# Non-local block in fp32: projections for four tiles at a time, and the exponential of a tile in two parts

## The edit

- `GROUP` goes from 2 to 4: phi and g are projected for four tiles at a time. The first group has two tiles (0 and 1), and reads x from the first theta stage instead of a load of its own; that stage is then refilled only after `project(0)`.
- `theta(0, 1)` comes ahead of `project(0)`; each score step of tile 0 comes one theta strip later; `project(1)` comes after the scores of tile 1 and not within them.
- The exponential of a tile is 3072 and then 3328 columns, each with a row sum of its own; the rounding of the first 1024 columns lies between them. VectorE adds the two sums and then takes the reciprocal; it does so in step 3 ahead of `products(T - 2, 3)` and no longer behind it.
- Tile 0, as the last tile before, has its first 1024 columns rounded in two halves, and VectorE makes the second half's remainder.
- The next to last tile's columns from 3072 on are rounded into a buffer of their own, `tail_hi`.
- At the crossing the theta strips of image 1 and the outputs of image 0 are interleaved in another order.
- The last strip's final additions are made in halves, and the last store is split in two, one of them issued by ScalarE. Two bias loads go from ScalarE's queue to SyncE's.

The core of the diff:

```diff
-    GROUP = 2
-    GROUPS = B * TILES // GROUP
+    GROUP = 4
+    GROUPS = B * TILES // GROUP + 1
+    assert GROUP == 4 and TILES % GROUP == 2
...
+        row_sum = [sb(f"row_sum{i}", [P, 2]) for i in range(2)]
+        whole_sum = [sb(f"whole_sum{i}", [P, 1]) for i in range(2)]
...
+        FIRST_EXP = 3 * PAIR
+        FINE = (0, LAST)
+        HALVES = ((0, BANK), (BANK, PAIR))
 
         def pieces(U):
 
             if U == LAST:
-                return LAST_PIECES
-            return tuple((start(steps[0]), end(steps[-1])) for steps in CHUNK_STEPS)
+                return HALVES + tuple((start(j), end(j)) for j in range(1, STEPS))
+            whole = tuple((start(steps[0]), end(steps[-1])) for steps in CHUNK_STEPS)
+            return HALVES + whole[1:] if U in FINE else whole
...
+        def probs_hi_of(U, first, last):
+
+            if U == LAST - 1 and first >= TAIL_HI:
+                return tail_hi[:, first - TAIL_HI:last - TAIL_HI]
+            return probs_hi[:, first:last]
+
+        def group_of(T):
+            return (T + 2) // GROUP
+
+        def first_of(G):
+            return max(0, G * GROUP - 2)
...
+            def period(T):
+                for j in range(STEPS):
+                    if j == PROJ_AT and T + 1 <= LAST and T + 1 == first_of(group_of(T + 1)):
+                        project(group_of(T + 1))
+                    if j == RECIP_AT:
+                        invert(T - 1)
+                    products(T - 2, j)
+                    score(T, j)
+                close(T)
+
             theta(0, 0)
+            theta(0, 1)
             project(0)
             step = 0
-            for j in range(1, STRIPS):
+            for j in range(2, STRIPS):
                 theta(0, j)
-                while strips_before_step(step) <= j:
+                while strips_before_step(step) < j:
                     score(0, step)
                     step += 1
             for j in range(step, STEPS):
                 score(0, j)
             close(0)
-            for T in range(1, LAST + 3):
-                own, _, multiplies = runs(T)
-                if T == TILES:
-                    for i in range(STRIPS):
-                        theta(1, i)
-                for j in range(STEPS):
-                    if j == PROJ_AT and own and T % GROUP == GROUP - 1 and T < LAST:
-                        project((T + 1) // GROUP)
-                    if T == TILES + 2:
-                        for i in OUTPUT_BEFORE.get(j, ()):
-                            output(0, i)
-                    if multiplies:
-                        products(T - 2, j)
-                    if own:
-                        score(T, j)
-                    if T == TILES + 1:
-                        for i in OUTPUT_AFTER.get(j, ()):
-                            output(0, i)
-                    if is_last(T):
-                        for i in range(strips_after(j - 1) if j else 0, strips_after(j)):
-                            output(B - 1, i)
-                close(T)
+            for j in range(STEPS):
+                if j == STEPS - 2:
+                    invert(0)
+                score(1, j)
+            close(1)
+            low(0)
+            project(1)
+            for T in range(2, TILES):
+                period(T)
...
+                if j == STEPS - 3:
+                    invert(LAST)
+                if j == STEPS - 2:
+                    low(LAST)
+                products(LAST - 1, j)
...
+            return stage[:, 0, :, 0:tiles_of(0) * P] if G == 0 else x_group[:, :, 0:tiles_of(G) * P]
...
+                if n == 0:
+
+                    sp.wait_ge(pair_filled, projection(0) + 1)
...
+                if i == STAGES + 3:
+                    load_group(1)
...
+                act.wait_ge(exp_done, 2 * U + 1 + (last > FIRST_EXP))
+                if U == LAST - 1 and first >= TAIL_HI:
+
+                    act.wait_ge(pair_filled, projection(GROUPS - 1) + 1)
+                elif U >= 1:
+
+                    act.wait_ge(y_filled, (U - 1) * STEPS + step_of(last - 1) + 1)
+                nc.scalar.activation(probs_hi_of(U, first, last), scores[U % 2][:, first:last],
+                                     ACT.Copy).then_inc(hi_ready, 1)
...
+            def exponentiate(U, h):
+
+                q, columns = U % 2, slice(0, FIRST_EXP) if h == 0 else slice(FIRST_EXP, N)
+                if h == 0:
+                    act.wait_ge(max_ready, U + 1)
+                nc.scalar.activation(scores[q][:, columns], scores[q][:, columns], ACT.Exp, bias=neg_max[q][:, :],
+                                     accum_out=row_sum[q][:, h:h + 1]).then_inc(exp_done, 1)
...
+            def softmax_head(U):
+                exponentiate(U, 0)
+                round_hi(U, 0)
+                if U in FINE:
+                    round_hi(U, VECTOR_PIECE)
+                exponentiate(U, 1)
...
+            def period(T):
+                U = T - 1
+                softmax_head(U)
+                scale_g(U, U % 2)
+                round_hi(U, 1)
+                if T + 2 <= LAST and T + 2 == first_of(group_of(T + 2)):
+                    round_x(group_of(T + 2))
+                if T + 1 <= LAST and T + 1 == first_of(group_of(T + 1)):
+                    round_phi(group_of(T + 1))
+                round_hi(U, 2)
+                round_hi(U, 3)
...
+                    if i == 1 and U + 3 <= LAST and U + 3 == first_of(group_of(U + 3)) and U + 3 >= first_of(2):
+                        x_part(group_of(U + 3))
...
+                dve.wait_ge(exp_done, 2 * U + 2)
+                nc.vector.tensor_reduce(whole_sum[U % 2][:, :], row_sum[U % 2][:, :], AX.X,
+                                        ALU.add).then_inc(sum_ready, 1)
+
+                dve.wait_ge(sum_ready, U + 1)
+                nc.vector.reciprocal(inv_sum[U % 2][:, :], whole_sum[U % 2][:, :]).then_inc(inv_ready, 1)
...
                 made, filled, drained, n = scores_of(T, j)
-                if j == RECIP_AT and T >= 1:
-                    invert_sum(T - 1)
...
+                    if b == B - 1 and j == STRIPS - 1:
+                        for h in range(2):
+                            nc.vector.scalar_tensor_tensor(out=columns[:, h, :], in0=halves[n % 2][:, h, :],
+                                                           scalar=bias_out[:, o:o + 1], in1=columns[:, h, :],
+                                                           op0=ALU.add, op1=ALU.add).then_inc(final_added, 1)
+                        continue
...
+            act.wait_ge(final_added, 4)
+            act.dma_start(outf[B - 1, :, 1, N - HALF:N], stage[:, s, 1, :]).then_inc(final_out, 16)
```

More of the change, by code:

```diff
@@ L175, in build_non_local_block @@
         WEIGHTS = 4
[L176 to L184, removed]
@@ L200, in hi_count, with vector_takes @@
+        def vector_takes(U, i):
+            return U in FINE and i == VECTOR_PIECE
         def hi_count(U, i):
-            return U * CHUNKS + i + 1
+            return sum(len(pieces(V)) for V in range(U)) + i + 1
         def lo_count(U, j):
[L206 to L218, removed]
+            whole = sum(not vector_takes(V, i) for V in range(U) for i in range(len(pieces(V))))
+            return whole + sum(first < end(j) and not vector_takes(U, i) for i, (first, _) in enumerate(pieces(U)))
@@ L224, in head_use, with strips_before_step, walk @@
             return STRIPS + HEAD_SCORES.index((T, j))
-        def walk(theta, project, score, products, output, close):
+        def strips_before_step(j):
+            return sum(i * STRIP < end(j) for i in range(STRIPS))
+        def walk(theta, project, score, products, output, close, invert, low):
+            def period(T):
[7 more added lines that the diff above has]
+                close(T)
             theta(0, 0)
+            theta(0, 1)
             project(0)
             step = 0
-            for j in range(1, STRIPS):
+            for j in range(2, STRIPS):
                 theta(0, j)
-                while strips_before_step(step) <= j:
+                while strips_before_step(step) < j:
                     score(0, step)
@@ new lines, in walk @@
+            close(1)
[3 more added lines that the diff above has]
+                period(T)
+            U = TILES - 2
+            for j in range(4):
+                products(U, j)
+            invert(U + 1)
+            theta(1, 0)
+            theta(1, 1)
+            products(U, 4)
+            theta(1, 2)
+            theta(1, 3)
+            products(U, 5)
+            products(U, 6)
+            for i in range(4, STRIPS):
+                theta(1, i)
@@ new lines, in walk @@
+            for j in range(STEPS):
+                products(U + 1, j)
+                if j in (2, 4, 6):
+                    output(0, j // 2 - 1)
+                score(TILES, j)
+            close(TILES)
+            for j in range(STEPS):
+                if j in (0, 1, 3, 4, 6):
+                    output(0, 3 + (0, 1, 3, 4, 6).index(j))
+                if j == RECIP_AT:
```

(146 more changed lines are left out.)

99 lines of the change are left out of this document (47 added, 52 removed).

## What the kernel has to compute

```python
theta = W_theta x + b        # 128 x N
phi   = W_phi x + b          # 128 x N
g     = W_g x + b            # N x 128
f     = theta^T phi          # N x N
p     = softmax(f, axis=1)   # over the positions of theta
y     = p g
out   = W y + b + x
```

## Where the time went without the edit

| | |
|---|---|
| time, median of 3 | 1905.46 us (1903.44 to 1906.69) |
| the profiled execution's own time; its span | 1906.26 us; 1904.5 us |
| TensorE busy | 1887.8 us (99%) |
| VectorE, ScalarE, GpSimd busy | 1647.9, 1305.7, 1560.7 us (87, 69, 82%) |
| TensorE's waits that the view of waits lists | 12.1 us: w_phi_lo 2.1, the x stages 1.9 (two), phi_lo 1.9, the memset ahead of the warm-up 1.5, probs_lo 1.3, y_sum 1.3, theta_lo 0.8, scores 0.7 and 0.6 |
| granted TensorE clock, mean | 0.998 of full speed |
| DMA in the stretch 20 to 40 us | share 0.81, 262 GB/s |

### Profiler output for the unedited kernel

One profiled execution on the slowest core, in us unless ns is written; L12 is line 12 of the kernel. 1 busy time (PEld: TensorE's weight loads), 2 busy tenths in 40 slices (PEclk: granted clock), 3 DMA queues, 4 the chain that ended last, 5 costly groups with the idle time before them and its releaser, 6 DMA issues.

```text
span 1904.5 us, 23574 instructions
## 1 busy us (share of the span) xinstructions
PE 1887.8 (99%) x8760; PEld 1555.6 (82%) x8760; DVE 1647.9 (87%) x2500; ACT 1305.7 (69%) x923; POOL 1560.7 (82%) x558
## 2 busy tenths in 40 slices
PE   8999999999999999999999999999999999999998
PEld 5888888888888888888777888888888888888885
DVE  3888888888888888888688888888888888888887
ACT  2777677677677677677555767767767767777762
POOL 0888888888888888888466888888888888888884
PEclk9999999999999999999999999999999999999999
DMA  6000000000000000000452000000000000000106
GB/s 213 12 7 6 12 7 6 12 6 6 12 6 7 12 6 7 12 6 6 144 162 74 7 12 6 6 12 6 6 12 7 6 12 6 6 12 6 58 1 224
DMA packets 39184, 54.52 MB, mean 29 GB/s; under 512 B 2720, under 2 KB 37024, under 8 KB 39072
## 3 DMA queue, kind: packets, MB, share of 16 engines
q1 hardware_dynamic: 38640, 52.96, 8.7%
q10 hardware_dynamic: 432, 0.07, 0.0%
HBM read 39.91 MB, written 13.11 MB: 28 GB/s over the span
## 4 chain that ended last, share of the span: by engine, by line
PE 97%; ACT 1%; POOL 1%; DVE 0%; DMA 0%; issue 0%; SPq 0%; DVEq 0%
PE y_pair L452 44%; PE pair L452 44%; PE pair L487 2%; PE pair L471 2%; PE pair L467 2%; PE pair L543 1%; PE y_pair L543 1%; POOL probs_lo L657 0%; DMA stage<-in_x_dram 0%; ACT scores L602 0%; ACT probs_hi L571 0%; DVE scores L754 0%; DVE y_sum L770 0%; ACT theta_hi L614 0%; DVE theta_lo L790 0%
## 5 line engine op out<-in xcount | busy, mean ns | idle before, releaser
L657 POOL TENSOR_TENSOR probs_lo<-scores,probs_hi 128x2048 fp32r<-128x2048 f32 (+2 forms) x403 | 1455.5, 3637 | 225.9 <-ACT probs_hi L571 225.9
L754 DVE TENSOR_SCALAR_CACHE_REDUCE scores<-pair 128x1024 f32<-128x1024 f32 (+1 forms) x696 | 771.6, 1109 | 67.6 <-PE pair L452 2.2
L770 DVE TENSOR_TENSOR y_sum<-y_pair,y_sum 128x1024 f32<-128x1024 f32 (+1 forms) x686 | 760.6, 1109 | 60.7 <-PE y_pair L452 6.3
L571 ACT ACTIVATE probs_hi<-scores 128x2048 fp32r<-128x2048 f32 (+2 forms) x404 | 615.6, 1526 | 198.8 <-PE y_pair L452 195.6
L602 ACT ACTIVATE scores<-scores,neg_max 128x6400 f32<-128x6400 f32 x100 | 565.8, 5658 | 57.8 <-DVE neg_max L780 57.8
L452 PE MATMUL y_pair<-probs_hi,g_lo 128*128 128x512 f32 (+1 forms) x1300 | 408.3, 389 | 2.7 <-POOL probs_lo L657 1.3
L452 PE MATMUL pair<-theta_hi,phi_lo 128*128 128x512 f32 (+1 forms) x1293 | 398.7, 383 | 2.7 <-DVE phi_lo L706 1.9
L452 PE MATMUL y_pair<-probs_lo,g_hi 128*128 128x512 f32 (+1 forms) x1300 | 399.9, 383 | 0.0
L452 PE MATMUL y_pair<-probs_hi,g_hi 128*128 128x512 f32 (+1 forms) x1300 | 399.1, 382 | 0.0
L452 PE MATMUL pair<-theta_lo,phi_hi 128*128 128x512 f32 (+1 forms) x1293 | 397.0, 382 | 0.0
L452 PE MATMUL pair<-theta_hi,phi_hi 128*128 128x512 f32 (+1 forms) x1293 | 396.2, 382 | 0.0
(11 more groups left out here) (48 smaller groups left out, 626.2 us busy)
## 6 DMA issues: line engine op xcount, KB each, us to landing
stage<-in_x_dram SPq DMA_DIRECT2D x56, 400.0 KB, 4.1
x_group<-in_x_dram SPq DMA_DIRECT2D x50, 256.0 KB, 2.8
out_dram<-stage SPq DMA_DIRECT2D x24, 400.0 KB, 3.1
spare<-in_x_dram SPq DMA_DIRECT2D x4, 800.0 KB, 6.8
out_dram<-spare SPq DMA_DIRECT2D x4, 800.0 KB, 4.2
w_theta<-in_theta_wT_dram SPq DMA_DIRECT2D x1, 128.0 KB, 2.6
w_phi<-in_phi_wT_dram SPq DMA_DIRECT2D x1, 128.0 KB, 6.4
w_g<-in_g_wT_dram SPq DMA_DIRECT2D x1, 128.0 KB, 6.9
```

The lines of the kernel that those rows point to most:

```text
L571: nc.scalar.activation(probs_hi[:, first:last], scores[U % 2][:, first:last], ACT.Copy).then_inc(hi_ready, 1)
L657: nc.gpsimd.tensor_tensor(probs_lo[q][:, first:last], scores[q][:, first:last], probs_hi[:, first:last].bitcast(f32), ALU.subtract).then_i ...
L754: nc.vector.tensor_scalar(columns_of(scores[T % 2], j), made[:, 0:end(j) - start(j)], 0.0, None, ALU.add, ALU.max, accum_out=step_max[T % ...
L770: made = nc.vector.tensor_tensor(columns_of(y_sum, j), products_of, columns_of(y_sum, j), ALU.add)
```

## On the chip

The kernel needs nearly the same time, 0.33% less.

The changed kernel takes 1899.0 us (median of 7, 1897.76 to 1900.5) where the kernel before takes 1905.46: a ratio of 0.9967, 95% interval 0.9957 to 0.9977, or 6.5 us less between the medians. The profiled execution took 1898.67 us, its span is 1896.9 us.

What follows compares the result with a forecast made beforehand. TensorE was taken to bound the kernel, busy 1887.8 us of a 1904.5 us span. Gains of 2.2 (steady), 3.9 (head), 0.7 (crossing) and 0.4 (tail) sum to 7.2, so 1898.3 us, range 1891.5 to 1904.5.

Steps and rivals of the forecast that it cites:

- Steady part: Periods of four tiles: one projection for four tiles replaces two for two, 0.09 us per four tiles, about 2.2 us over 24 groups.
- Head: Start of the kernel: new orders remove waits and idle clock loss, less a delay of the x loads; net 3.9 us gained.
- clock term: Head: idle time lowers the clock to 0.94 in one 20 us stretch and 0.98 in the next, some 1.6 us.
- give-back: Head: stage held until project(0) delays x loads by 6 us, blocks then follow the matmuls closely; 3.8 us given back.
- 6.1 us of waits: Head: waits on w_phi_lo (2.1), phi_lo (1.9), theta_lo (0.8) and probs_lo (1.3); new orders put other work before each.
- Crossing: Between the images: of 1.3 us of waits on scores, 0.7 go.
- Tail: End of the kernel: half-size last addition and stores give 0.7 us, the last tile's later sum costs 0.3; net 0.4 gained.
- 0.3 back: Tail: last tile's sum comes later, behind two roundings; VectorE waits on it ahead of its y_sum additions, costing 0.3 us.
- The halved last addition: Tail: the half-size last addition, together with the stores, gives 0.7 us.
- The way to slower: Step 3: x_lo doubles from 1.30 us between two remainders TensorE needs; 0.5 us wait per group, doubled by clock, brings 1910.

## Looking back

### Why the prediction was right in sum, and where its terms were not

Forecast were 1898.3 us; measured are 1899.0, 6.5 less than before (ratio 0.9967, 0.9957 to 0.9977). The main cause of the gain is twofold, and both parts are shown. First, the new order of the head: alone, on the kernel before, it took 4.3 us off (1902.1 us, clock 1.00 throughout the head). Second, projections for four tiles together with the reciprocal half a step earlier: they take 0.16 us off every four tiles, 3.7 us in all. Projections for four tiles alone made the kernel 4.3 us slower (1910.69), with a wait in each group; with the earlier reciprocal as well it took 1905.65, its steady part the gain of the changed kernel and its head slower; and the changed kernel with only the reciprocal put back took 1906.94. The earlier reciprocal with projections for two tiles was not run; the kernel before has no wait of TensorE there for it to take away. The tail then takes 1.94 us back.

The sum came out by luck: in the profiled executions, which differ by 7.6 us, the terms of the steady part and the head were 1.5 and 1.9 us too small, and those of the crossing and the tail 0.7 and 2.3 us too good.

- *Steady part, 2.2 us: the sign right, the size too small.* Measured by the length of four periods it is 71.56 to 71.40 us, 0.16 in each of 23 groups of four tiles, 3.7 us. The prediction had counted six matmuls fewer (0.06 us) and one step of 1.39 us for 1.36. It left out that the second piece behind a projection is slow too, and the projection of g a little: the chain has 0.71 + 0.90 + 1.39 + 1.38 us twice before, and 1.36 + 1.78 + 1.38 + 1.36 once after with the ordinary 1.36 + 1.36 in the other place, 8.76 against 8.60. From the rows, two matmuls of 256 columns take 2 x 118.3 ns and one of 512 takes 226.7, so some 10 ns go with each matmul whatever its width. The Trainium skill (TensorE: Matmul & The Clock Gate, "Wait — 56ns, not 53.3ns?") states a fixed cost of about 2.5 ns per matmul on top of its columns at 2.4 GHz; the trace has the same kind of cost, and four times the size.

- *Head, 3.9 us net: too small, by its clock term and its give-back.* The prediction took 6.1 us of waits as gone, added 1.6 us of clock, and gave 3.8 back. The clock term was read from 40 to 80 us only; windows of 5 us show some 3.4 us, half of it at 10 to 20 us, behind the 2.13 us in which TensorE waited for w_phi_lo. All of it is gone. The give-back of 3.8 us for the x stage held until project(0) did not come: TensorE's two waits on x sum to 1.3 us, less than the 1.9 before, since project(0) was done at 13.9 us. Those waits vary: in the two kernels that differ from the changed one only in the exponential, the first of them was 2.25 and 2.01 us where it is 0.62 in the changed kernel, and tile 17 began 0.65 and 1.86 us later. The head gave 5.85 us, 4.14 of them by the orders alone.

- *Crossing, 0.7 us of its 1.3 us of waits: missed.* The waits did fall from 1.3 to 0.7 us, but from tile 49 to tile 53 the stretch became 0.16 us shorter (118.44 to 118.28), which its one projection for four tiles explains. Score steps that now follow an output strip directly take longer: four take 1.55 or 1.56 us and not 1.36, and a short last one 0.51 and not 0.36. A list of waits does not hold such time.

- *Tail, 0.4 us better: the wrong sign.* It lost 1.94 us. The step at fault is the one on the late sum of the last tile, for which VectorE waits ahead of its y_sum additions, "0.3 back". Against the kernel before the wait looks small: the last tile's products begin 29.27 us after the start of tile 99's period, 29.13 before, and the tail's waits for probs_lo and y_sum sum to 2.55 us, 2.7 before. But with the last tile's exponential in one part and all else as changed they begin after 28.21 us. So the late sum costs 1.06 us of wait, hidden by a gain of 0.9 that the forecast did not count, and 1.5 us of clock, which it put at nothing: in place of 0.3 us, 2.7 us by the medians. Before, 5 us of work lay between two waits of 1.34 us, and the clock stayed at 1.00. In the changed kernel VectorE stood 1.27 us before the second row sum, with y_sum additions that TensorE needed behind it; TensorE then idled 1.05 and 1.30 us with 0.6 us of work between, and the granted clock fell to 0.66 for 5 us: the next twelve matmuls took 4.58 us that had taken 3.00. With the last tile's exponential in one part the stand, one of the two waits and the fall are gone, the twelve matmuls take 3.09 us, and the kernel took 1896.28 us. The two parts are not all of the cause. With them kept and the reciprocal of every tile put back, TensorE first waited for GpSimd, the waits were 1.52 and 1.33 us with 5 us of work between, and the clock stayed up; with no exponential in two parts, but four-tile projections and the earlier reciprocal on the kernel before, TensorE waited 1.87 us for y_sum and the twelve matmuls took 4.58 us too. The halved last addition, forecast at 0.7 us with the stores, gave nothing: from TensorE's end to the span's end are 4.56 us, 4.47 before.

- *The way to slower, GpSimd late for step 3: the mechanism was right, and it is what decides whether the larger group pays.* In the period in which x_lo is made, four numbers tell it, in us from the start of the period:

| | first of the two remainders starts | x_lo | second ends | TensorE wants it |
|---|---|---|---|---|
| before | 13.50 | 1.30 | 23.9 | 25.24 |
| changed | 12.33 | 2.44 | 23.9 | 25.24 |
| GROUP = 4 alone | 13.49 | 2.42 | 25.1 | 25.24, signal late |
| changed, old reciprocal | 13.68 | 2.44 | 25.3 | 25.24, waits |

The earlier reciprocal gives 1.17 us and x_lo takes 1.14. The prediction said 1.3 us to spare and 1.1 back, as measured. Its price was too high: with the old reciprocal the wait was 0.4 us and not 0.5, and the clock did not fall for it, so the kernel took 1906.94 us. The prediction's 1910 us is also not what it says: 24 waits of 0.5 us on top of 1898.3 are 1910.3 without any doubling, and doubled by the clock they would be 1922. The Trainium skill (GPSIMD Engine Reference, "3.1 Elementwise — side-by-side cycle accounting") gives 4497 ns for a GpSimd addition of 2048 fp32 columns; the subtraction here takes 4.63 to 4.65 us, so the trace agrees within 4%.

The two exponentials, for all their place in the change's name, carry none of its gain: with every exponential in one part and all else as changed the kernel took 1895.93 us, and four periods the same 71.40. What they cost is in the tail.

Open: what gave the last 1.7 us of the head's 5.85, and how much of the tail's fall in clock every execution has. The seven executions of the changed kernel have mean clocks of 0.998 to 1.000, so it is not alike in all.

### What to carry to other kernels

Cutting the bounding engine's work in a period pays only if the helper whose work grew still meets its deadline in that period: write down, from the start of the period, when each helper's result is ready and when it is wanted, and look for the small operation (here a reciprocal of 0.15 us on a third engine) whose place sets the helper's start. Judge a stretch by marks at equal work in both traces and not by its list of waits, since steps that run slower without waiting stand in no such list. Where an engine must wait for a late result ahead of work that TensorE needs, the price can be the wait and then TensorE's clock as well; waits of the same sum with work between them cost no clock here.

### What the runs showed of the hardware

- TensorE's granted clock fell after waits in some places and not in others of nearly the same length. In the head it fell after waits of 2.13 us (to 0.81 and 0.85 in windows of 5 us) and 1.86 us (0.75 and 0.91), and in the tail after 1.05 and 1.30 us with 0.6 us of work between (0.66) and after a single 1.87 us (0.74). It stayed at 1.00 after single waits of 1.34, 1.53 and 1.72 us. Length alone does not tell: in the head, at the same wait for x, it fell to 0.66 after 2.01 us in one kernel and stayed at 1.00 after 2.25 us in another.
- The kernel of the head's orders alone had executions within 0.4 us of each other (1901.98 to 1902.39 in ten), all at a mean clock of 0.999 or 1.000. Of nineteen executions of the kernel before beside it, three took 1903.52 to 1903.62 us at 0.999 or 1.000, and the others 1905.49 to 1906.93 at 0.998. So the head's falls in clock seem to be part of that spread, and most of what the new orders gain at the median, which was not tested by itself.
- Additions of 400 columns in the tail took 0.6 us each, where one of 800 takes 1.05, so halving the last addition made it 0.15 us longer. The last store, half as large, took no less: from the last addition's end to the end of the span are 3.4 us in both kernels.
